# First pair routed after its own five groups, and a reordered end of the convolution stage

### Which function is being tuned?

```python
x = x + conv_ref(ln_over_channels(x))
t = to_tokens(x)
t = t + ffn_ref(ln_over_channels(t))

# conv_ref
y = silu(conv1x1(x));  a, m = y[:, :64], y[:, 64:]
probs = softmax(m.mean((2, 3)) @ W_r.T + b_r)      # per image: 2 of 4 experts
moe = sum(gate[e] * silu(conv3x3(m, W_exp[e]) + b_exp[e]))
out = silu(conv1x1(concat([a, m, moe])))

# ffn_ref
top_w, top_i = top_k(x @ Wg + bg, 2)               # per token: 2 of 8 experts
out = sum(softmax(top_w) * (gelu(x @ W1[e] + b1[e]) @ W2[e] + b2[e]))
```

### Which lines change?

Seven things change.

- Constants are loaded through ScalarE's queue with their own semaphore; the mean product waits for two loads only. The first pair comes in three pieces and has one statistics chain over all of them. TensorE starts with matmuls on a zeroed tile.
- The first pair's five groups go through alone, with alternating PSUM banks for the spread; then it is routed. Its first convolution step is written out, with pair 1's first groups between the rows of the convolution.
- Expert weights are requested as each choice is known. Pair 2's loads and the weight split wait until then.
- The first matmul of `cv2` comes before the wait on `s`, and late groups use a second PSUM bank.
- In the last pair, ranks other than the last part's move behind the first row of the next group's convolution.
- The region ends of the first pass are split over two queues, those of the second pass are spread over eight rounds. The tables are computed with three doubling steps, the first pass first; the first weights and addresses are read before the meeting point or the waits.
- In the second stage GpSimd's row scatters wait for each 128-row part of a tile, in the tiles outside the loop; two activation tables are called up early.

```diff
-        FIRST = ((0, 1), (1, NG))
+        PIECES = ((0, 1), (1, 3), (3, NG))
 ...
-                return {"chain": (at, 1), "choose": (at, 2), "rank": (at, 0), "number": (at + 1, 0)}
+                last = p == len(parts(i)) - 1
+                return {"chain": (at, 1), "choose": (at, 2), "rank": (at, 0) if last else (at + 1, 1),
+                        "number": (at + 1, 0)}
 ...
+        def z_bank(i, g, im):
+            return psM[:, 3, 0:CT] if im == 0 or has_cv1(i, g) else psG[:, 0:CT]
 ...
-            sp.wait_ge(nb0_ok, 2)
+            conv_weights(0)
             load_xt(2)
             for g in range(NG):
                 load_xc(2, g)
 ...
-                if f == 0 and isinstance(t.k, int) and t.r == 1:
-                    region_ends(1)
+                if f == 0 and isinstance(t.k, int) and 0 <= t.r < EF:
+                    region_ends(1, (t.r,))
 
             sp.wait_ge(pads_ok, 1)
-            region_ends(0)
+            region_ends(0, range(EF // 2))
 ...
+            sp.wait_ge(cv2_ok, NP * NC)
+            sp.wait_ge(table_ok, 1)
+            load_w(0, Tile(0, 0))
             sp.wait_ge(end1, 4)
-            load_w(0, Tile(0, 0))
+            firsts = [address(0, Tile(0, k)) for k in range(2)]
 ...
+            pool.wait_ge(gates_ok, 1)
             load_raw(0)
             load_raw(1)
 ...
             pe.wait_ge(const_ok, 1)
-            pe.wait_ge(w_in, 144)
-            pe.wait_ge(pad_ok, 1)
+            pe.wait_ge(w_in, 32)
 ...
-            for a in range(LEAD):
-                cv1(a // NG, a // NG, a % NG, 0)
-                spread((a + 1) // NG, (a + 1) // NG, (a + 1) % NG)
-                cv1(a // NG, a // NG, a % NG, 1)
-                if a == NG:
-                    router(0)
+            spread(0, 0, 1)
+            for g in range(NG):
+                cv1(0, 0, g, 0)
+                cv1(0, 0, g, 1)
+                if g + 2 < NG:
+                    spread(0, 0, g + 2)
+            pe.wait_ge(c_in, 112)
+            router(0)
+            pe.wait_ge(pad_ok, 1)
+            conv(0, 0, 0, 0)
+            spread(1, 1, 0)
+            conv(0, 0, 0, 1)
+            cv1(1, 1, 0, 0)
+            cv1(1, 1, 0, 1)
+            spread(1, 1, 1)
+            conv(0, 0, 0, 2)
+            cv1(1, 1, 1, 0)
+            cv1(1, 1, 1, 1)
 ...
+            act.wait_ge(pads_ok, 1)
+            for e in range(EF // 2, EF):
+                first = act.value_load(padrow[0:1, 0, e:e + 1], min_val=0, max_val=EF * REGION - TR)
+                act.dma_start(rows[0][bass.ds(first, TR), :].rearrange("(p j) c -> p j c", j=NJ),
+                              blank[:, :, :]).then_inc(pad_out[0], 16)
```

More of the change, by code:

```diff
@@ L99, in build @@
         blank = sb(ctx, "blank", [128, NJ, ROWW])
+        warm = sb(ctx, "warm", [128, 1])
+        rev = sb(ctx, "rev", [128, EF])
+        tq = sb(ctx, "tq", [128, NT, EF])
+        tk = sb(ctx, "tk", [128, 5, 2, EF])
+        tki = sb(ctx, "tki", [128, 2, EF], I32)
+        tqe = sb(ctx, "tqe", [128, NT])
+        tqm = sb(ctx, "tqm", [128, 2, NT])
         s1 = ExitStack()
@@ L143, in build @@
         idx = sb(s1, "idx", [128, 2, TP], U32)
[L144 to L149, removed]
+        idle = sb(s1, "idle", [128, CT], F32R)
         xr = sb(s1, "xr", [128, 2, TP, ROWW + EF])
@@ L173, in build @@
         ranks = psK[:, 0:(TP + 1) * 2 * EF].rearrange("p (t e) -> p t e", e=2 * EF)
-        x0_in = [sem("x0_in0"), sem("x0_in1")]
+        x0_in = [sem(f"x0_in{k}") for k in range(3)]
         xt_in = [sem("xt_in0"), sem("xt_in1")]
@@ L182, in build @@
         w_in = sem("w_in")
+        c_in = sem("c_in")
+        idle_ok = sem("idle_ok")
         const_step = sem("const_step")
@@ L229, in build @@
         pad_out = [sem("pad_out0"), sem("pad_out1")]
+        table_ok = sem("table_ok")
         end1 = sem("end1")
@@ L302, in norms, with spread_bank, has_cv1 @@
             return found
+        def spread_bank(i, g):
+            if i == 0 and g % 2 == 1:
+                return psM[:, 1:3, :].rearrange("p b n -> p (b n)")
+            return psT
+        def has_cv1(i, g):
+            return i * NG + g + LEAD < NP * NG
+        def z_bank(i, g, im):
+            return psM[:, 3, 0:CT] if im == 0 or has_cv1(i, g) else psG[:, 0:CT]
         def wait(eng, sm, value):
@@ L336, in load_xt @@
                 sp.dma_start(xt[:, i % 2, :], x[:, i, :]).then_inc(xt_in[i % 2], 16)
-            for k, (a, b) in enumerate(FIRST):
+            for k, (a, b) in enumerate(PIECES):
                 sp.dma_start(xt[:, 0, a * GT:b * GT], x[:, 0, a * GT:b * GT]).then_inc(x0_in[k], 16)
@@ L341, in _ @@
                     sp.dma_start(wcv1_s[:, :], wcv1).then_inc(w_in, 16)
[L342 to L347, removed]
+                    sp.dma_start(wg_s[:, :], wg).then_inc(w_in, 16)
+            for g in range(NG):
                 load_xc(0, g)
@@ L351, in _ @@
                 load_xc(1, g)
-            sp.wait_ge(nb0_ok, 2)
[L353 to L361, removed]
             def conv_weights(i):
-                sp.wait_ge(eid_ok, 2 * i + 2)
                 wait(sp, conv_ok, (i - 1) * NG)
-                for im in range(2):
-                    for k in range(2):
+                for k in range(2):
+                    sp.wait_ge(eid_ok, 2 * i + k + 1)
+                    for im in range(2):
                         e = sp.value_load(eid[0:1, i:i + 1, k, im:im + 1], min_val=0, max_val=EC - 1)
@@ L377, in next_xt @@
                     load_xt(i)
+            conv_weights(0)
+            load_xt(2)
+            for g in range(NG):
+                load_xc(2, g)
             next_xt(3)
-            conv_weights(0)
+            sp.dma_start(w_split[:, :, 4 * HID:WS], wffn[:, :, 2 * HID:WF]).then_inc(bias_out, 16)
+            sp.wait_ge(blank_ok, 2)
+            for f in range(2):
+                sp.dma_start(rows[f][EF * REGION:ROWS, :].rearrange("(p j) c -> p j c", j=NJ), blank[:, :, :]
+                             ).then_inc(null_out, 16)
             next_xt(4)
@@ L389, in _, with region_ends @@
                         load_xc(i + XP, g)
-            def region_ends(f):
-                for e in range(EF):
+            def region_ends(f, experts):
+                for e in experts:
                     first = sp.value_load(padrow[0:1, f, e:e + 1], min_val=0, max_val=EF * REGION - TR)
-                    sp.dma_start(rows[f][bass.ds(first, TR), :].rearrange("(p j) c -> p j c", j=NJ), blank[:, :, :]
-                                 ).then_inc(pad_out[f], 16)
+                    sp.dma_start(rows[f][bass.ds(first, TR), :].rearrange("(p j) c -> p j c", j=NJ),
+                                 blank[:, :, :]).then_inc(pad_out[f], 16)
             def load_w(f, t):
@@ L406, in load_x, with address, fetch @@
                 wait(sp, y_out[t.x], 16 * NJ * t.used)
-                first = sp.value_load(table[0:1, f, bass.ds(local(f, t), 1)], min_val=0, max_val=EF * REGION)
+                fetch(f, t, address(f, t))
+            def address(f, t):
+                return sp.value_load(table[0:1, f, bass.ds(local(f, t), 1)], min_val=0, max_val=EF * REGION)
+            def fetch(f, t, first):
                 sp.dma_start(xg[:, t.x, :, :], rows[f][bass.ds(first, TR), :].rearrange("(p j) c -> p j c", j=NJ)
@@ L429, in _ @@
             sp.wait_ge(pad_out[0], 16 * EF)
-            load_x(0, Tile(0, 0))
-            load_x(0, Tile(0, 1))
+            for k in range(2):
+                fetch(0, Tile(0, k), firsts[k])
             load_w(0, Tile(0, 1))
@@ L435, in _ @@
             load_w(1, Tile(0, NT + 1))
+            sp.wait_ge(pad_out[1], 16 * EF)
+            firsts = [address(1, Tile(0, NT + k)) for k in range(2)]
             for k in range(SX):
                 sp.wait_ge(y_out[k], 16 * NJ * len(range(k, NT, SX)))
-            sp.wait_ge(pad_out[1], 16 * EF)
-            load_x(1, Tile(0, NT))
-            load_x(1, Tile(0, NT + 1))
+            for k in range(2):
+                fetch(1, Tile(0, NT + k), firsts[k])
             rounds(sp, 1, round_)
@@ L522, in rows_out @@
             def rows_out(f, t):
-                pool.wait_ge(yo_ok, t.n + 1)
+                if not isinstance(t.k, int):
+                    pool.wait_ge(yo_ok, (t.n + 1) * NJ)
                 wait(pool, row_ok, t.n)
@@ L526, in rows_out @@
                 for j in range(NJ):
+                    if isinstance(t.k, int):
+                        pool.wait_ge(yo_ok, t.n * NJ + j + 1)
                     where = xg[:, t.x, j, f:f + 1].bitcast(U32)
@@ L554, in spread @@
                 if i == 0:
-                    pe.wait_ge(nb0_ok, min(g, 1) + 1)
+                    pe.wait_ge(nb0_ok, 1)
+                    wait(pe, xn_ok, g - 1)
                 else:
                     pe.wait_ge(nb1_ok, i)
-                wait(pe, xn_ok, i * NG + g)
+                    pe.wait_ge(xn_ok, i * NG + g)
+                bank = spread_bank(i, g)
                 for t in range(TG):
                     k = g * TG + t
```

(150 more changed lines are left out.)

### What does the profiler show before the change?

How to read it: one execution, slowest core, us unless ns; L and a number is a source line. 1 busy time by engine, 2 the same in 40 slices (tenths; PEclk the granted TensorE clock), 3 DMA queues, 4 the chain that set the end, 5 groups by cost and what they waited for, 6 DMA issues and landing times. The chain is left out here.

```text
span 1357.8 us, 23478 instructions
## 1 busy us (share of the span) xinstructions
PE 1206.9 (89%) x6422; PEld 919.5 (68%) x6422; DVE 931.2 (69%) x2579; ACT 769.9 (57%) x1386; POOL 758.2 (56%) x874
## 2 busy tenths in 40 slices
PE   3399999999999885289999999999499999999994
PEld 2266666666666553168888888887388888888883
DVE  4737777776755656457777777777277777777773
ACT  1135454645546434257777777776376777777773
POOL 4310745745263366126676677667256667666766
PEclk9699999999999988589999999999799999999997
DMA  9723355443231222867797868584355767646550
GB/s 350 244 76 96 124 183 165 171 118 105 76 102 48 69 85 83 329 234 248 225 317 262 295 228 290 158 277 156 141 178 198 252 222 242 228 164 217 187 175 12
DMA packets 88321, 248.85 MB, mean 183 GB/s; under 512 B 37444, under 2 KB 37716, under 8 KB 79024
## 3 DMA queue, kind: packets, MB, share of 16 engines
q1 hardware_dynamic: 56560, 168.88, 38.3%
q0 software_dynamic: 31680, 79.01, 16.0%
HBM read 216.02 MB, written 89.91 MB: 225 GB/s over the span
## 5 line engine op out<-in xcount | busy, mean ns | idle before, releaser
L828 ACT ACTIVATE h<-psM,wset 128x512 f32<-128x512 f32 x456 | 300.7, 686 | 206.9 <-PE psM L550 206.7
L550 PE MATMUL psM<-xh,wset 128*128 128x512 f32 x912 | 371.8, 408 | 5.8 <-DVE xl L1181 5.8
L1193 DVE TENSOR_TENSOR hl<-h,hh 128x1024 fp32r<-128x1024 f32 x228 | 279.4, 1225 | 116.7 <-ACT hh L834 112.8
L508 POOL DMA_INDIRECT first_rows<-xr,idx x200 | 196.4, 982 | 219.6 <-DVEq L1062 162.0
L529 POOL DMA_INDIRECT second_rows<-xg x228 | 241.0, 1057 | 80.5 <-issue 80.3
L533 POOL DMA_INDIRECT out<-xg x228 | 237.6, 1042 | 82.1 <-issue 82.1
L550 PE MATMUL psM<-yp,wcur 64*128 64x320 f32 x1440 | 219.3, 446 | 12.9 <-DMA wcur<-wexp 12.9
L550 PEld LDWEIGHTS psM<-xh,wset 128*128 128x128 f32 x912 | 172.7, 189 | 43.4 <-DVE xl L1181 7.5
L550 PE MATMUL psT<-hh,wset 128*128 128x512 f32 x456 | 185.4, 407 | 1.0 <-DVE hl L1193 1.0
L550 PE MATMUL psG<-hh,wset 128*128 128x512 f32 x456 | 184.8, 406 | 1.0 <-DVE hl L1193 1.0
L550 PEld LDWEIGHTS psM<-yp,wcur 64*128 64x128 f32 x1440 | 134.2, 189 | 75.8 <-issue 14.3
(11 more groups left out here) (149 smaller groups left out, 1775.2 us busy)
## 6 DMA issues: line engine op xcount, KB each, us to landing
wset<-w_split SPq DMA_DIRECT2D x114, 1026.5 KB
xg<-first_rows SPq DMA_DIRECT2D x57, 520.0 KB, 4.8
xg<-second_rows SPq DMA_DIRECT2D x57, 520.0 KB, 3.7
x0T<-xc SPq DMA_DIRECT2D x40, 320.0 KB, 4.2
xt<-x SPq DMA_DIRECT2D x7, 1600.0 KB, 8.5
first_rows<-blank SPq DMA_DIRECT2D x9, 520.0 KB, 3.9
second_rows<-blank SPq DMA_DIRECT2D x9, 520.0 KB, 4.1
wcur<-wexp SPq DMA_DIRECT2D x32, 144.0 KB, 3.1
```

What stands on the lines that cost most here:

```text
L508: pool.indirect_dma_start(rows[0], bass.IndirectOffsetOnAxis(ap=idx[:, u, t:t + 1], axis=0), xr[:, u, t, 0:ROWW], None).then_inc(scat[u][g ...
L550: return pe.matmul(o, l, r, start=start, stop=stop)
L828: act.activation(h[:, c, :], psM[:, c, :], ACT.Gelu, bias=bias(t, c)).then_inc(h_ok, 1)
L1193: dve.tensor_tensor(hl[:, t.two, a:a + 2, :], h[:, a:a + 2, :], hh[:, t.two, a:a + 2, :].bitcast(F32), ALU.subtract).then_inc(hl_ok, 1)
```

### How fast was the old version?

| | us |
|---|---|
| median of three runs | 1360.91 |
| all three runs | 1358.88, 2348.06, 1360.91 |
| profiled execution, its own time | 1359.56 |
| its span, first to last instruction | 1357.8 |
| TensorE busy in the span | 1206.9 (89%) |
| VectorE / ScalarE / GpSimd busy | 931.2 / 769.9 / 758.2 |

### What was expected?

TensorE was taken to set the pace nearly everywhere, with gains only where it stands still. Gains of 19 + 5 + 6 + 6 + 1 = 37 us, with 1 off for overlap, gave 1325 us, range 1313 to 1339.

### Did it help?

The edit saved 2.3% of the run time.

The median is 1329.57 us (four runs, 1327.79 to 1331.0) against 1360.95 before: 31.4 us less. The ratio of the runs is 0.9774, 95% interval 0.9753 to 0.9794, which is 2.3% or 30.7 us; one run before, of 2348.06 us, was slow and is not in it. The profiled execution took 1330.66 us, its span is 1328.9.

A forecast was written before the change was run, and what follows sets the result against it.

The forecast's parts named there:

- Head: Before the first convolution: 7 us from statistics, 12 from pair 1, 4 from expert weights, minus 4; net about 19.
- Pair 1's two groups come back among the convolution's rows: minus 4: In the first convolution step: pair 1's two groups, moved off the path before it, cost 4 us again there.
- Last pair: End of first stage: ranks behind a convolution row save perhaps 3 us, second PSUM bank most of 5.0; together 5.
- Hand-over: Between the stages: half the region ends on ScalarE's queue, and earlier tables and addresses, give about 6 us.
- First pass's load wait: In the second stage: spreading the second pass's region ends over the rounds removes the 6.4 us load wait.
- Second pass: At the start of the second pass: addresses read early save about 1 us.
- The strongest way to slower: Delayed weight split and loads, pair 1's groups and VectorE's moved statistics eat the head's gain and more: 1368 us.

### Why was the prediction right in direction, and where its terms were off?

The prediction was 1325 us, within 1313 to 1339, from five gains; measured were 1329.57. The main cause of the 30.7 us is the earlier start of the first convolution, of which about 12 us survive; then come the second pass's region ends, zero rows now stored over eight rounds (7.6 us measured alone), and the late groups of the last pair (6 to 11 us). That the sum came so near is in part luck: the head and the hand-over between the stages gave 13 us less than forecast, the last pair and the first pass some 5 us more.

**Head, predicted 19, measured 12.** The forecast of the gain before the first convolution was right in each part. It starts at 40.73 us instead of 64.14, which is 23.4 us. The first pair's statistics were ready 6.3 us earlier (predicted 7), the second pair's work, pair 1, left 12.2 us (12), and from the second choice of expert to the convolution it took 7.0 us instead of 11.2 (4). The step that failed is what comes back afterwards, "Pair 1's two groups come back among the convolution's rows: minus 4": that term was 10.4. The first group grew by 5.3 us, as pair 1's groups now stand between its convolution rows, which is near the 4. The second grew by 5.1, which the sum left out: VectorE runs pair 2's 25 statistics (4.9 us) ahead of the residual addition, TensorE waits 3.7 us for it and then, at a granted clock of 0.59 from 62 to 65 us, does the ten matmuls behind it in 2.49 us instead of 1.43 and 24 convolution matmuls in 4.04 us instead of 3.50. With the head alone the kernel took 1347.26 us, 11.8 less than before, so the 19 were never there. Moving those statistics one group later removed the wait, but the next group took 1.5 us more and the time did not change measurably (ratio 0.9773 against 0.9774, each within 0.002): part of the wait moved with VectorE's work, and where the rest went is open.

**Last pair, predicted 5, measured 6 to 9 in the traces.** The forecast was 3 us from ranks moved behind a convolution row and most of 5.0 us from a second PSUM bank, less what VectorE's chain swallows. With the old ranks, order and bank put back in the changed kernel, the stretch from the sixth pair's last rows to the last rank grew by 6.1 us; over eight profiled kernels it is 130.6 to 132.2 us with the old late groups and 123.3 to 124.7 with the new. By the times the step back cost 11 us, some 4 either way. The waits for `z` (5.0 us in all) and all but 0.5 of 3.8 us for `s` went, the latter because the first matmul of each pair of matmuls no longer waits for `s`. The rank waits did not shrink: 16.6 us against 16.0. So the 3 us from the ranks did not come, and 3.3 us from `s`, which the sum did not count, came in their place.

**Hand-over, predicted 6, measured nothing.** This step failed. The forecast was that TensorE restarts earlier when half of the zero rows behind the experts' regions are stored from ScalarE's queue and tables and addresses come sooner. From the last rank to the restart it is 22.9 us, before 23.0. The issue did get shorter, 5.7 us from two queues instead of 11.6 from one. But the DMA engines' share was already 0.96 to 1.00 while one queue issued, and from issue to landing a store now took 7.4 us instead of 3.8: the same 7.1 MB moved between the last rank and the restart. The Trainium skill states the rule in "DMA: Bandwidth & Descriptors", section "Issuing engines are not separate DMA queues": transfers started by several engines run on the same 16 DMA engines, and only the time of starting them is saved. The trace agrees: the issue is 5.9 us shorter, the share is 1.01 and the restart no earlier. Two runs bear it out: with all these stores back on one queue the restart came after 23.9 us, and with four stores more, 2.1 MB, after 27.8. GpSimd's drain, which the engines' meeting point waits for, does not decide: with one queue it ended 2.7 us sooner behind the last rank, and the restart was no sooner. The early weight load does not add time: its 1 MB goes among the stores, so the row load goes out later and takes less.

**First pass's load wait, predicted 6, measured 8.** With the region ends of the second pass spread over eight rounds, and nothing else changed, the kernel took 7.6 us less and its first pass 8.1 us less by the traces; with the whole change the first pass took 9.0 us less (399.7 to 390.7 us), and the 0.9 between them are not told apart. The step was sized by the 6.4 us wait only. Behind it the matmuls of 512 columns ran at 0.63 us instead of 0.39, at a granted clock of 0.83 over the stretch from 590 to 610. Before, the row load stood behind all eight stores in the SyncE queue and was issued 11.7 us after the first; spread, it stands behind one. Unlike in the hand-over, the bytes found room: TensorE had work, and the DMA engines' share between 560 and 580 us was 0.50 to 0.56.

**Second pass, predicted 1.** Addresses read before the wait were to save it. The wait before the pass shrank from 15.4 to 14.8 us, and the pass itself by 0.7. The row scatters in parts of a tile and the early activation tables were not tried alone.

The strongest way to slower, that delayed work would eat the head's gain, was half seen: VectorE's moved statistics did delay the second group, by 5 us and not by the whole gain. The delayed weight split, now until 105 us, was done before GpSimd's first scatter at 124.

### What carries over to other kernels?

When work leaves the path to the first critical operation, ask where it goes: here 10 of 23 us came back within two groups, because the moved work stood in front of the next operations on its engine, half of it on TensorE and half on VectorE. Look at the DMA share before dividing a run of large transfers between queues: at a share near 1 a shorter issue only made each transfer land later after it (7.4 us instead of 3.8). At a lower share a burst of stores still keeps the loads behind it in its queue from being issued (here, at 0.79, the load went out 11.7 us after the first store); one by one between the loads of a steady stage the same stores cost no wait.

### What did the runs show of the hardware?

GpSimd's drain behind its indirect scatters, the last to reach the meeting point, ended 2.3 us after the last scatter had landed, in two kernels: at 542.5 us behind a landing at 540.2 with the stores on two queues, at 533.6 behind one at 531.4 with all of them on one. It took 15.8 us and 13.0, and 12.4 in the kernel before. The last five scatters took 5.0 to 7.9 us to land among the stores of two queues and 3.3 to 5.2 among those of one. Four more stores, issued behind the last scatter, left the drain at 15.8.

Three kernels with the same first stage ended it at 518.5, 522.4 and 524.6 us in their profiled executions. Most of that difference stood before the sixth pair's last rows (395.1, 398.9 and 399.9); from there to the last rank they took 123.4, 123.5 and 124.7. So a difference of a few us between two single traces is an effect only where the stretch repeats from trace to trace.
